# Setup and attention in one block, row products at the head of setup, and sixteen input buffers for the experts

## What was changed

Setup and attention become functions that return their engine programs, and one block runs both, so that the engines do not meet between them; semaphores take the place of the meeting. Attention's small tiles get memory that setup doesn't use (`APART`), and SyncE issues two groups of transfers in another order. The four products for `mod_rows` move from the end of setup to its head, into four banks, and their copies with them. The experts' input gets sixteen buffers in place of eight. Changes of indentation alone are left out.

```diff
+APART = 2 * (4 * 12 + 4 * TPB + NPART * 2 * TPB + P // 2 + 16 + B * E) + 4 * TPB
...
+        with nc.Block() as block:
+            @block.sync
+            def _(sp):
+                of_setup[0](sp)
+                of_attention[0](sp)
...
+            @block.tensor
+            def _(pe):
+                of_setup[4](pe)
+                of_attention[4](pe)
...
 # setup
+    ROW_BANKS = (2, 3, 6, 7)
...
 # ScalarE
+        def copy_rows(b):
+            act.wait_ge(s_rows, b + 1)
+            act.activation(mod_rows[:, b], psum[:, ROW_BANKS[b], :].rearrange("p (j e) -> p j e", j=4),
+                           ACT.Copy).then_inc(s_rowsb, 1)
+
+        copy_rows(0)
+        copy_rows(1)
         modulate(0)
+        copy_rows(2)
+        copy_rows(3)
...
             over_batches(act, step)
-            for b in range(B):
-                act.wait_ge(s_rows, b + 1)
-                act.activation(mod_rows[:, b], psum[:, b % 2, :].rearrange("p (j e) -> p j e", j=4),
-                               ACT.Copy).then_inc(s_rowsb, 1)
...
 # vector engine, in step(b) behind rest_of of q, and no longer at the end
+            if b == 0:
+                dve.wait_ge(s_rowsb, B)
+                dve.tensor_scalar(mod_rows[:, :, 2, :], mod_rows[:, :, 2, :], 1.0, None, ALU.add).then_inc(s_mod, 1)
...
 # TensorE
+        def rows_of(b):
+            pe.matmul(psum[:, ROW_BANKS[b], :], c_bc[:, b, :], wmod_sb[:, 2 * E:6 * E], start=True, stop=True).then_inc(s_rows, 1)
+
+        pe.wait_ge(s_c, 4)
+        rows_of(0)
+        rows_of(1)
         pe.wait_ge(s_const, 1)
         turn(0)
+        rows_of(2)
+        rows_of(3)
         pe.wait_ge(s_w, 48)
...
 # attention, SyncE
         load(0, L)
+        sp.wait_ge(*ready["ones"])
         load(1, G)
-            for s, value in s_setup_stored:
-                sp.wait_ge(s, value)
+        rows(0, G)
+        load(1, L)
         for name, w in (("wo", woT), ("wr", wrT), ("wg", wgT), ("wu", wuT)):
             sp.dma_start(dense_w[name][:, :], w).then_inc(s_dense_w, 16)
...
-            rows(0, G)
-            load(1, L)
...
 # attention, GpSimd before the gates; ScalarE, vector engine and TensorE at their start
+        pool.wait_ge(*ready["mod_rows"])
...
+        for stored in ready["stored"]:
+            act.wait_ge(*stored)
...
+        dve.wait_ge(*ready["values"])
...
+        for what in ("turned", "rests", "values", "constants"):
+            pe.wait_ge(*ready[what])
...
 # experts
+    TILES_IN = 16
+    s_in = [sem(f"rows{i}_in") for i in range(TILES_IN)]
...
-    h_in = [part(RW) for _ in range(8)]
+    h_in = [part(RW) for _ in range(TILES_IN)]
...
-        for i in range(LOOPS):
-            for c in range(8):
-
-                sp.wait_ge(s_back[c % 4], i * 32 + (c // 4) * 16 + 16)
-                load(i, c + 8)
+        for c in range(ET):
+            if c >= TILES_IN:
+                sp.wait_ge(s_back[c % 4], 16 * ((c - TILES_IN) // 4 + 1))
+            row = sp.value_load(tile_row[0:1, c:c + 1], min_val=0, max_val=NE * REGION + NE * P - P)
+            sp.dma_start(h_in[c % TILES_IN], sorted_d[bass.ds(row, P), :]).then_inc(s_in[c % TILES_IN], 16)
```

More of the change, by code:

```diff
@@ L83, in adaln_kernel, with _ @@
         s_load = [[sem(f"unit{u}_global_heads_in"), sem(f"unit{u}_local_heads_in")] for u in range(NU)]
[L84 to L87, removed]
+        *of_setup, ready = setup(nc, sem, psum, work, x, x_sb, wqT, wkT, wvT, bo, bo_sb, cT, wmod, ident, identb,
+                                 masks, mod_cols, mod_rows, q_parts_d, k_parts_d, v_d, s_load)
+        of_attention = attention(nc, sem, psum, work, attn_sb, ident, identb, masks, q_parts_d,
+                                 k_parts_d, v_d, s_load, ready, x_sb, bo_sb, mod_rows, dense_w, woT, wrT, wgT, wuT, wdT,
+                                 sorted_d)
+        with nc.Block() as block:
[3 more added lines that the diff above has]
+                of_attention[0](sp)
+            @block.gpsimd
+            def _(pool):
+                of_setup[1](pool)
+                of_attention[1](pool)
+            @block.scalar
+            def _(act):
+                of_setup[2](act)
+                of_attention[2](act)
+            @block.vector
+            def _(dve):
+                of_setup[3](dve)
+                of_attention[3](dve)
+            @block.tensor
+            def _(pe):
+                of_setup[4](pe)
+                of_attention[4](pe)
         feed_forward(nc, sem, psum, work, x_sb, attn_sb, ident, mod_cols, mod_rows, dense_w, gate_up, down,
@@ L132, in setup @@
           mod_rows, q_parts_d, k_parts_d, v_d, s_load):
-    at = [UNIT * NU]
+    at = [UNIT * NU + APART]
     def part(n, dt=F32):
@@ L490, in setup, with on_sync @@
-    return [(s, B // 2 * 16 * NPART) for of in s_stored for s in of] + [(s, B // 2 * 16) for s in s_vstored]
+    def on_sync(sp):
+        xv = x.rearrange("b (t p) e -> b p t e", p=P)
+        sp.dma_start(x_sb[:, 0:TPB, :], xv[0]).then_inc(s_x0, 16)
+        sp.dma_start(c_sb, cT).then_inc(s_wm, 16)
+        sp.dma_start(wmod_sb, wmod).then_inc(s_wm, 16)
+        for b in range(1, B):
+            sp.dma_start(x_sb[:, b * TPB:(b + 1) * TPB, :], xv[b]).then_inc(s_x, 16)
+        for b in range(B):
+            cols = bass.ds(b * S, S)
+            q_parts, v_sb = both_parts[b % 2], both_v[b % 2]
+            for w, parts_d in enumerate((q_parts_d, k_parts_d)):
+                sp.wait_ge(s_parts[w], b * 2 + 2)
+                for i in range(NPART):
+                    sp.dma_start(parts_d[:, i, :, cols], q_parts[:, w, i]).then_inc(s_stored[w][b % 2], 16)
+            sp.wait_ge(s_v, b * 2 + 4)
+            sp.dma_start(v_d[bass.ds(b, 1)].rearrange("o p n -> (o p) n"),
+                         v_sb.rearrange("p t h w -> p (t h w)")).then_inc(s_vstored[b % 2], 16)
+            if b == 0:
+                for s in s_stored:
+                    sp.wait_ge(s[0], 16 * NPART)
+                sp.wait_ge(s_vstored[0], 16)
+                sp.wait_ge(s_ones[0], 1)
+                load_unit(sp, work, q_parts_d, k_parts_d, v_d, s_load, 0, G)
@@ new lines, in on_scalar, with modulate, step, first @@
+    def on_scalar(act):
+        act.sem_inc(s_v, 2)
+        act.dma_start(wq_sb, wqT).then_inc(s_w, 16)
+        act.dma_start(wk_sb, wkT).then_inc(s_w, 16)
+        act.dma_start(wv_sb, wvT).then_inc(s_w, 16)
+        act.wait_ge(s_wm, 32)
+        act.activation(c_exp, c_sb, ACT.Exp, scale=-1.0).then_inc(s_cexp, 1)
+        def modulate(b):
+            act.wait_ge(s_modb, b + 1)
+            if not isinstance(b, int) or b > 0:
+                act.wait_ge(s_vproj, b * 2)
+            for c in range(2):
+                act.wait_ge(s_xT, b * 2 + c + 1)
+                act.activation(hT[:, c * HALF:(c + 1) * HALF], psum[:, c, :], ACT.Identity,
+                               scale=mod_b[:, 1:2], bias=mod_b[:, 0:1]).then_inc(s_hT, 1)
+        def copy_rows(b):
[4 more added lines that the diff above has]
+        copy_rows(1)
+        modulate(0)
+        copy_rows(2)
+        copy_rows(3)
+        def step(b):
+            q_parts, v_sb = both_parts[b % 2], both_v[b % 2]
+            def first(w):
+                if b > 1:
+                    act.wait_ge(s_stored[w][b % 2], b // 2 * 16 * NPART)
+                for n, cols in halves(w):
+                    act.wait_ge(s_proj, b * 4 + n + 1)
+                    act.activation(q_parts[:, w, 0, cols], psum[:, 2 + n, :], ACT.Copy,
+                                   scale=SCALE if w == 0 else 1.0).then_inc(s_p1, 1)
+            def second(w):
+                for n, cols in halves(w):
+                    act.wait_ge(s_rest, b * 4 + n + 5)
+                    act.activation(q_parts[:, w, 1, cols], rest[:, w, cols], ACT.Copy).then_inc(s_p2, 1)
+            first(0)
+            second(0)
+            first(1)
+            if b > 1:
+                act.wait_ge(s_vstored[b % 2], b // 2 * 16)
+            for c in range(2):
+                act.wait_ge(s_vproj, b * 2 + c + 1)
+                act.activation(v_sb[:, c * 4:(c + 1) * 4, :, 0:D],
+                               psum[:, 6 + c, :].rearrange("p (t h d) -> p t h d", t=4, h=H),
+                               ACT.Copy).then_inc(s_v, 1)
+            if follows(b):
+                modulate(b + 1)
+            second(1)
+        over_batches(act, step)
@@ new lines, in on_tensor, with turn, step @@
+    def on_tensor(pe):
+        pe.wait_ge(s_wm, 32)
+        pe.wait_ge(s_c, 3)
+        for n, j in enumerate((0, 1, 3, 4)):
+            mm = pe.matmul(psum[:, 4, n * B:(n + 1) * B], wmod_sb[:, j * E:(j + 1) * E], c_silu, start=True, stop=True)
+        mm.then_inc(s_cols, 1)
+        def turn(b):
+            pe.wait_ge(s_xn, b + 1)
+            for c in range(2):
+                for t in range(4):
+                    mm = pe.transpose(psum[:, c, t * P:(t + 1) * P], xn[:, c * 4 + t, :], ident[:, :])
+                mm.then_inc(s_xT, 1)
+        def rows_of(b):
```

(257 more changed lines are left out.)

828 lines of the change are left out of this document (250 added, 578 removed).

## The program it belongs to

```python
mod = (silu(c) @ wmod).reshape(4, 6, 1, -1)
sa, ca, ga, sb, cb, gb = mod[:, 0], ..., mod[:, 5]          # ga, gb kept at least 0.25 from zero
h = layernorm(x) * (1 + ca) + sa
q, k, v = h @ Wq.T * scale, h @ Wk.T, h @ Wv.T              # 16 heads of 8
x = x + ga * (softmax(masked(q @ k.T)) @ v @ Wo.T + bo)     # heads 0-7 causal, 8-15 also within 32
h = layernorm(x) * (1 + cb) + sb
logits = h @ w_router.T                                     # top 1 of 16, score = sigmoid(logit)
expert = (up * silu(gate)) @ down_proj[e]                   # gate, up = score * h @ gate_up_proj[e]
shared = (silu(h @ w_gate.T) * (h @ w_up.T)) @ w_down.T
out = x + gb * (shared + expert)
```

## The kernel as it stood

| what | value |
|---|---|
| median of 3 runs | 595.15 us |
| profiled execution, its own time | 601.07 us |
| its span in the trace | 599.3 us |
| TensorE matmuls busy | 504.8 us (84%) |
| vector engine busy | 388.1 us (65%) |
| ScalarE busy | 318.8 us (53%) |
| GpSimd busy | 182.7 us (30%) |
| setup, to the first instruction of attention | 0 to 61.89 us |
| experts' gate and up products, L1777 | 384 records, 276 ns each |
| experts' scattered stores, L1697 | 48, 1040 ns each |

### Its profile

How to read it: one execution, slowest core, us unless ns; L and a number is a source line. 1 busy time by engine, 2 the same in 40 slices (tenths; PEclk the granted TensorE clock), 3 DMA queues, 4 the chain that set the end, 5 groups by cost and what they waited for, 6 DMA issues and landing times. The chain is left out here.

```text
span 599.3 us, 15883 instructions
## 1 busy us (share of the span) xinstructions
PE 504.8 (84%) x6108; PEld 305.4 (51%) x6108; DVE 388.1 (65%) x943; ACT 318.8 (53%) x530; POOL 182.7 (30%) x270
## 2 busy tenths in 40 slices
PE   1877869999999999999999998778999779889900
PEld 1544424463544545445454542465766468879800
DVE  6794875958768696785977830165877445555507
ACT  0576004767667675775858669434665225445500
POOL 7442870010000101001010072026455206556614
PEclk9898556999989999999999999965999899999955
DMA  7169728033330333303234000191010312222218
GB/s 184 35 182 340 213 58 143 4 77 73 71 75 8 83 68 72 78 5 92 56 73 77 3 5 1 52 349 57 20 36 32 93 41 76 76 77 81 67 52 242
DMA packets 63531, 51.37 MB, mean 86 GB/s; under 512 B 24657, under 2 KB 48209, under 8 KB 63457
## 3 DMA queue, kind: packets, MB, share of 16 engines
q1 hardware_dynamic: 57600, 43.45, 28.5%
q0 software_dynamic: 2592, 5.33, 2.9%
q10 hardware_dynamic: 3264, 1.58, 0.9%
HBM read 31.82 MB, written 18.12 MB: 83 GB/s over the span
## 5 line engine op out<-in xcount | busy, mean ns | idle before, releaser
L867 ACT ACTIVATE work<-psum 128x1024 f32<-128x1024 f32 (+2 forms) x224 | 187.3, 872 | 121.4 <-PE psum L988 58.7
L901 DVE TENSOR_REDUCE work<-psum 128x1 f32<-128x512 f32 (+3 forms) x320 | 180.0, 630 | 21.3 <-PE psum L1074 19.9
L1066 PE MATMUL psum<-work 56*128 56x512 bf16 (+3 forms) x384 | 101.6, 353 | 5.2 <-DVE psum L886 4.9
L1024 PE MATMUL psum<-work 128*9 128x512 f32 (+3 forms) x768 | 80.6, 493 | 0.3 <-ACT work L881 0.3
L790 POOL TENSOR_TENSOR work<-work 128x32 bf16<-128x32 f32 x16 | 4.0, 252 | 239.9 <-DVE work L907 200.1
L978 PE MATMUL psum<-work 59*128 59x512 bf16 (+3 forms) x384 | 71.0, 334 | 2.7 <-ACT work L867 2.2
L1066 PEld LDWEIGHTS psum<-work 56*128 56x128 bf16 x384 | 30.5, 96 | 77.3 <-DVE work L901 64.3
L1697 POOL DMA_INDIRECT expert_d<-work x48 | 49.9, 1040 | 52.7 <-ACT work L1724 36.2
L1777 PE MATMUL psum<-work 128*128 128x128 f32 x384 | 50.9, 276 | 1.3 <-DVE work L1742 1.3
L938 DVE RECIPROCAL work<-psum 128x16 f32<-128x16 f32 x32 | 8.2, 255 | 63.2 <-PE psum L1049 63.2
L1777 PEld LDWEIGHTS psum<-work 128*128 128x128 f32 x384 | 46.6, 192 | 1.5 <-ACT work L1711 1.5
(11 more groups left out here) (193 smaller groups left out, 912.6 us busy)
## 6 DMA issues: line engine op xcount, KB each, us to landing
work<-q_parts_d SPq DMA_DIRECT2D x64, 64.0 KB
work<-gate_up_dram SPq DMA_DIRECT2D x1, 4096.0 KB, 14.1
work<-sorted_d SPq DMA_DIRECT2D x48, 64.5 KB, 1.9
q_parts_d<-work SPq DMA_DIRECT2D x12, 256.0 KB, 3.7
k_parts_d<-work SPq DMA_DIRECT2D x12, 256.0 KB, 3.6
work<-q_parts_d SPq DMA_DIRECT2D x32, 96.0 KB
work<-k_parts_d SPq DMA_DIRECT2D x32, 96.0 KB
v_d<-work SPq DMA_DIRECT2D x4, 576.0 KB, 4.8
```

Of the source, the lines that this page charges most:

```text
L867: act.activation(dst, src, ACT.Exp).then_inc(s_exp, 1)
L901: dve.tensor_reduce(maxes[G][:, SIDE[h], first:first + by * (count - 1) + 1:by], bank[:, 0:count * cols].rearrange("p (c k) -> p c k", c=c ...
L1024: mm = pe.matmul(psum[32 * h:32 * h + VW, OUT, q0 - half * HALF:HALF], v_u[u][:, kb, h, :], probs[(s * STEPS + c) % NPROBS][:, SIDE[h], 0: ...
L1066: mm = pe.matmul(bank[:, to:to + cols], q_rep[u][products(f), p, qt * P:(qt + 1) * P], k_rep[u][products(f), p, k0:k0 + cols], start=to == ...
```

## Measured

Faster: a run takes 2.6% less time than it did.

The changed kernel takes 582.37 us, the median of 4 runs (581.35 to 584.38). The kernel before, with one more run beside the three ahead of it, has a median of 598.19 us (4 runs, 594.19 to 602.6). The ratio is 0.9735, with a 95% interval of 0.9691 to 0.978: faster by 2.65%, or 15.8 us (13.2 to 18.5). The profiled run took 581.35 us, with a span of 579.6 us.

The account below looks back on a forecast made before the run. The prediction took GpSimd's chain to bound the seam and waits for input tiles to slow the experts: 595.15 - 4.9 + 0.5 - 10 = 580.8 us, between 574 and 588.

Parts of the forecast that it names:

- 4.9 us at the seam between setup and attention: Setup to attention: GpSimd's chain before its first split begins at 56.9 instead of 61.89, saving 4.9 us.
- 0.5 us lost at the head of setup: Head of setup: four added products take 3.8 us, mostly hidden by waits for normalised rows and for GpSimd; 0.5 us charged.
- 10 us at the experts: Experts: sixteen buffers start loads some 11 us earlier and end TensorE's 10.7 us of input waits; 10 us counted.
- a vector engine that keeps the experts at their old pace (590 us): Experts: a miss called more likely than the clock, in which the vector engine holds the old pace; 590 us.
- 4.9 us and not 7.6: Seam: maxima reductions could end at 78 instead of 85.5, but GpSimd's chain ends at 80.8, limiting the gain to 4.9 us.
- the 80.8 forecast: Attention: GpSimd's chain of blank rows and gates, begun at 56.9, ends at 80.8 us, before the first split.
- The forecast's way to 601 us: From 120 to 300 us: TensorE's clock granted at 0.89 instead of 0.99, costing 20 us; strongest way to a slower time.
- The start from 595.15 us: Whole kernel: the time before the change, 595.15 us, from which the forecast subtracts its gains.

Follow-up runs that it names:

- the second run of the changed kernel: The changed kernel, unaltered, timed again beside the one with the blank rows later: 584.29 us, 0.9752 of before.

## Afterwards

### Why the prediction was right

The forecast was 580.8 us, from 4.9 us at the seam between setup and attention, 0.5 us lost at the head of setup and 10 us at the experts. Measured were 582.37 us, and a ratio of 0.9735 (0.9691 to 0.978) where the forecast amounts to 580.8 / 595.15 = 0.976.

**The main cause is the experts' input buffers.** The forecast said that TensorE's waits for input tiles, 10.7 us, come from loads that wait for the store of the tile eight before, and that sixteen buffers end them. They did: no such wait is left. With sixteen buffers as the only change the kernel was 9.6 us faster (ratio 0.984, 0.9762 to 0.9918), against 15.8 us for the whole change. The changed kernel put back to eight buffers had these waits again, 14 of them and 7.5 us in all. The stretch of the 48 tiles shrank to between 72.07 and 73.52 us in all five runs with sixteen buffers, from 81.70 to 83.48 us in the three runs with eight. TensorE was then busy 20.00 of 20 us and took a tile per 1.45 us, so it sets the pace of the stretch now. GpSimd, with 15 stores of 14.39 us in all and 0.4 us of issue at each, is level with it, as forecast. The alternative that the forecast named, a vector engine that keeps the experts at their old pace (590 us), did not come about.

**The seam gave what was forecast, for the reason forecast, by the trace.** The forecast said that GpSimd's chain of blank rows and gates, not the start of the maxima, would set the first split, and so 4.9 us and not 7.6. From GpSimd's last subtraction of setup to the first split it took 30.92 us before (29.92 us in a second run of that code) and 25.74 to 25.78 us in three runs with the joined block and the products at the head (sixteen buffers twice, eight once): 4.2 to 5.2 us less. In the changed kernel the split came at 79.54 and not at the 80.8 forecast, most of it because that last subtraction began 1.0 us earlier in this run. Taking the 3.8 us of blank rows out of that chain brought the split 2.7 us closer still, and then GpSimd waited for the maxima, 0.98 us. In time, the changed kernel with eight buffers was 3.2 us faster than before (interval 1.0 to 5.4), which agrees with 4.4 us (4.9 less 0.5) but can't settle it to the microsecond. Buffers and seam measured apart add up to 12.8 us, and together they gave 15.8 us and, timed a second time, 14.8 us (ratio 0.9752); intervals of several us cover the gap. The other order of SyncE's transfers was in every run with the joined block and was not tested by itself.

**Both halves of the seam's change were needed.** The row products moved to the head under two separate blocks left the time as it was (ratio 0.9993): attention began 0.4 us after SyncE had issued its last store, as before, while TensorE's idle time grew from 4.87 to 7.39 us. The joined block with the products still at the end kept the distance from last subtraction to split at 29.80 us, as the maxima started at 60.13 us and GpSimd then waited 3.94 us for them. The forecast named both as what held the maxima back, but priced them as one step; it did not have that the vector engine's addition, late, would run into GpSimd's fill of the blank rows and take 2.29 us instead of 0.43.

**The head was overcharged.** The forecast charged 0.5 us for the four added products, as the vector engine's wait of 2.24 us for GpSimd, ahead of batch 1, would swallow their delay. The wait shrank to 1.88 us and batch 1 was normalised 0.09 us later, with the products at the head at 23.66 to 23.88 us in five runs and without them at 23.57 to 23.77 us in three. The first two products took 3.44 us, most of it while TensorE would have waited for the normalised rows, and the last two 1.88 us. The forecast missed that the projections behind them would be shorter: they began 1.0 us later, but their eight records took 3.60 us in all five runs with the products ahead of them, against 4.55 to 5.87 us in the three without, and so ended at 21.74 us where they had ended at 21.70. The granted clock reads 1.00 from 17 to 22 us in all these runs, so the rows show no cause for that.

**The part between seam and experts shows the spread of single runs.** It was 4.3 us shorter in the changed kernel's first profiled run than before. The same program took 396.16, 400.93 and 402.83 us there in three runs, at a granted clock of 0.97, 0.94 and 0.94 from 90 to 480 us; the kernel before had 400.50 us at 0.94. So none of the 4.3 us can be credited to the change. What lowers the clock in one run and not in another stays open. The forecast's way to 601 us, by a clock of 0.89 between 120 and 300 us, did not come about: the granted clock was 1.00 there in the profiled run and 0.98 in the second, against 0.99 before.

The start from 595.15 us was itself low: with more runs the kernel before had medians of 597.69 to 598.41 us. That, and not a term of the sum, is why the forecast lies 1.6 us under the measured time while the measured gain, 15.8 us, is above the 14.4 us forecast.

### What to carry to other kernels

Where an input buffer is given back only by a store of the result, count its round trip in tiles: here eight buffers were too few at 1.45 us per tile, and doubling them took away 10 us of waits. Before joining two blocks, list for each engine what it still has to do before the first thing that others wait for; the gain is what the longest of these lists leaves, and the next gain lies in moving work out of that list. To judge a change of a few microseconds by traces, measure between two marks close around it, and read the granted clock beside every stretch that is compared: one program's middle stretch alone varied by 6.7 us here, with the clock.

### What the runs showed of the hardware

A vector engine operation can be stretched by a GpSimd one. The addition to `mod_rows` (128x512) took 0.43 us before, and 2.29 us when it started inside GpSimd's 3.51 us fill of the blank rows (from 56.99, the fill ending at 59.00, the addition at 59.28). The vector engine's fold of the maxima (128x16, two inputs in SBUF) took 0.18 us beside an idle GpSimd, and 1.25 us when it started 0.03 us behind a GpSimd multiplication of 1.26 us; the two ended at 77.72 and 77.70. In the second run of the changed kernel it took 0.92 us in the same way. The reductions from PSUM ran beside the same GpSimd work in 0.63 us each on average, before as after. The Trainium skill says, in "SBUF — State Buffer", section "SBUF: two separate sides", that GpSimd shares a port pair with the vector engine as an exclusive lock, held for a whole instruction, against operations of the vector engine in a two-port mode or, if GpSimd's operation reads SBUF, with two SBUF inputs. The traces agree: the stretched operations end 0.02 to 0.28 us behind GpSimd's. No row here names the mode of the addition.
